# Six slots for rounded tiles and six for raw ones in place of four and eight

## The chip, the cores and the metric

The kernel runs on one core of one Trainium2 chip. The metric is the device time of one execution in microseconds (us), the median of several executions. The engines of a core are PE (matrix multiply, with PEld for its weight loads), DVE (vector), ACT (scalar), POOL and SP, which here issue transfers; 16 DMA engines move data between the device memory (HBM) and the on-chip memory (SBUF).

## What is computed

A layer of a graph network over 10,000 users and 10,000 items with 128 features, all in float32:

```python
def _L0_gnn_ref(user_feat, item_feat, adj, W_item, b_item, W_user, b_user):
    h = item_feat @ W_item.T + b_item
    b = user_feat @ W_user.T + b_user
    return jax.nn.relu(adj @ h + b)
h = jnp.maximum(_layernorm(x, axis=-1), 0.0)
x = x + _L0_gnn_ref(h, item_feat, adj, W_item, b_item, W_user, b_user)
```

`adj` is 10000 x 10000, so `adj @ h` is nearly all of the work and its 400 MB are nearly all of the traffic.

## The kernel before

The result is built transposed, users along the free axis. Users are cut into five groups of 2048 (the last has 1808), each with four PSUM banks of 512 columns. The 10,000 items are cut into 78 chunks of 128 and a rest of 16. For each group `g` and chunk `c` there is one raw tile of 128 items x 2048 users (1 MiB), 390 tiles in all, numbered n = 78 g + c.

PE multiplies in the format fp32r, so each float is split in two. ACT rounds the raw tile (`round_hi`, L382) into a slot of `hi_ring`; DVE subtracts that from the raw tile (`subtract_lo`, L496) and writes the low part over the raw tile itself, since `lo_ring` lies at the address of `a_ring`. PE then runs, for each of four banks, three matmuls (`tile`): low weights on hi (L795), high weights on hi (L796), high weights on lo (L802). The last L802 of a tile raises `chunk_used`. In group 0 the first tiles are rounded and subtracted in four or two parts (L390, L505), so that PE can begin early.

Three loops thus run over the same tiles on ACT, DVE and PE, and SP issues the loads (`load_tile`, L273). Two rings limit how far each may run ahead. `hi_ring` has S_SLOTS slots: ACT may round tile n when PE has used tile n - S_SLOTS (`slot_free`). `a_ring` has A_SLOTS slots: SP may load tile n when PE has used tile n - A_SLOTS:

```python
s, old = n % A_SLOTS, n - A_SLOTS
if old >= 0:
    sp.wait_ge(chunk_used[old % S_SLOTS], old // S_SLOTS + 1)
sp.dma_start(a_ring[:, s, 0:group_w(g)], adj_tiles[n, :, 0:group_w(g)]).then_inc(a_loaded[s], 16)
```

Everything on SP goes out in the order of the code: in group 0 the item features come in 13 pieces (`load_piece`, each for six chunks), and the item weights are applied on PE three chunks at a time (`h_trio`, L721); at chunk 30 of every group the left-over rows of 16 items are loaded in four transfers (L281). POOL issues the transfers of the user side on its own queue: `rows` (for the layer norm, L323), `y` (the values of x that are added at the end, called x loads here, L326, each when ACT has rounded a certain tile) and the stores (L343). The layer norm of the next group's rows, the rounding of its result and the emptying of the banks (`empty`, L630) are fixed among the tiles on DVE, ACT and PE by a table of chunk numbers.

Of the kernel before, what the change touches and what calls it, by code (L numbers as in the profile page):

```python
# [48 lines left out]

CHUNKS = N_ITEM // P  # L50
REM = N_ITEM - CHUNKS * P
A_SLOTS = 8
S_SLOTS = 4
PAIR = 2
ROWS_BLOCK = 64
REM_ROWS = 3 * REM + 2
# [13 lines left out]
PIECE_TILES = PIECE_TRIOS * TRIO  # L70
# [45 lines left out]
def bank_w(g, k):  # L116
    return LAST_BANK_W if g == GROUPS - 1 and k == ACC_BANKS - 1 else BANK_W
# [16 lines left out]
def group_w(g):  # L134
    return sum(bank_w(g, k) for k in range(ACC_BANKS))


def graph_layer(nc, adj_tiles, adj_rem, item_t, x_slices, x_t, mean_of, w_item_and_bias, w_user_t, b_user, out_t):
    with ExitStack() as ctx:
        def sb(name, shape, dt=F32):  # L140
            return ctx.enter_context(nc.sbuf_tensor(name, shape, dt))

        def sem(name):
            return ctx.enter_context(nc.semaphore(name))
# [8 lines left out]

        hi_ring = sb("hi_ring", [P, S_SLOTS, SLOT_W], F32R)
        h_hi = sb("h_hi", [P, CHUNKS, HID], F32R)
        h_lo = sb("h_lo", [P, CHUNKS, HID], F32R)
        ring_at = nc.sbuf_base
        a_ring = sb("a_ring", [P, A_SLOTS, SLOT_W])
        lo_ring = nc.alloc_sbuf_tensor_at("lo_ring", [P, A_SLOTS, SLOT_W], F32R, offset=ring_at)

# [42 lines left out]
        item_rem_loaded = sem("item_rem_loaded")  # L203
        a_loaded = [sem(f"a_loaded{s}") for s in range(A_SLOTS)]
        part_hi = sem("part_hi")
# [27 lines left out]
        lo_written = sem("lo_written")  # L233
        chunk_used = [sem(f"chunk_used{s}") for s in range(S_SLOTS)]
        acc_done = sem("acc_done")
# [21 lines left out]
        @block.sync  # L257
        def _(sp):

            def load_piece(piece):  # L260
                slot = piece % ITEM_SLOTS
                if piece >= ITEM_SLOTS:

                    sp.wait_ge(h_done, PIECE_TRIOS * (piece - ITEM_SLOTS + 1))
                sp.dma_start(items[:, slot, :], item_t[:, piece * PIECE_W:(piece + 1) * PIECE_W]).then_inc(item_loaded[slot], 16)

            def load_tile(g, c):
                n = g * CHUNKS + c
# [6 lines that stand above are left out]
            def load_rem(g):  # L275
                if g > 0:

                    sp.wait_ge(rem_lo_set, PAIR * g)
                for k in range(ACC_BANKS):
                    row, n = k % PAIR * ROWS_BLOCK, BANK_W  # L280
                    sp.dma_start(a_rem[row:row + REM_ROWS, k // PAIR, 0:n], adj_rem[g * ACC_BANKS + k, :, 0:n]).then_inc(rem_loaded, 16)  # L281

            def load_small():
                sp.dma_start(items_rem[:, :], item_t[:, CHUNKS * P:N_ITEM]).then_inc(item_rem_loaded, 16)
                sp.dma_start(wu[:, :], w_user_t).then_inc(user_loaded, 16)
                sp.dma_start(spread[:, :], mean_of).then_inc(spread_loaded, 16)
                sp.dma_start(bu[:, :], b_user).then_inc(user_loaded, 16)

            def store(k):
                sp.wait_ge(y_ready[k], GROUPS)  # L290
                sp.dma_start(out_t[GROUPS - 1, :, k, 0:bank_w(GROUPS - 1, k)], y[:, k, 0:bank_w(GROUPS - 1, k)]).then_inc(last_stored, 16)

            sp.dma_start(items[:, 0, 0:TRIO_W], item_t[:, 0:TRIO_W]).then_inc(item_first_loaded, 16)
            load_tile(0, 0)
            sp.dma_start(items[:, 0, TRIO_W:PIECE_W], item_t[:, TRIO_W:PIECE_W]).then_inc(item_loaded[0], 16)
            load_tile(0, 1)
            load_tile(0, 2)
            load_piece(1)
            for c in range(3, A_SLOTS):
                if c == PIECE_TILES:  # L300
                    load_piece(2)
                load_tile(0, c)
            for g in range(GROUPS):
                for c in range(CHUNKS):
                    if g == 0 and c == SMALL_AFTER:
                        load_small()
                    if c == REM_AFTER:
                        load_rem(g)
                    if g == 0 and c % PIECE_TILES == 0 and 2 <= c // PIECE_TILES < PIECES - 1:
                        load_piece(c // PIECE_TILES + 1)  # L310
                    if g > 0 or c >= A_SLOTS:
                        load_tile(g, c)
            for k in range(ACC_BANKS):
                store(k)
            sp.wait_ge(last_stored, 16 * ACC_BANKS)
# [48 lines left out]
        def _(act):  # L364
# [7 lines left out]
            def slot_free(g, c):  # L372
                n = g * CHUNKS + c
                if n >= S_SLOTS:

                    act.wait_ge(chunk_used[n % S_SLOTS], n // S_SLOTS)

            def round_hi(g, c):
                n, cols = g * CHUNKS + c, slice(0, group_w(g))
                tile_there(g, c)  # L380
                slot_free(g, c)
                nc.scalar.copy(hi_ring[:, n % S_SLOTS, cols], a_ring[:, n % A_SLOTS, cols]).then_inc(hi_written, 1)  # L382

# [502 lines left out]
```

## Time and profile before

| | |
|---|---|
| median of 3 runs | 1091.55 us (1091.31 to 1091.62) |
| profiled execution | 1091.64 us, of which the span is 1089.8 us |
| PE busy | 1084.4 us (100%), 4952 matmuls |
| DVE busy | 989.2 us (91%) |
| ACT busy | 776.2 us (71%) |
| DMA | 422.98 MB, mean 388 GB/s |

The span runs from the first to the last instruction. Busy times add up what an engine did; they don't say what was late. For that one reads who waited for whom, and the chain of work that ended last. A load's "time to landing" runs from its issue on SP to its last byte, and so holds the time in which it stands behind earlier transfers.

### The profile page before, as it was taken

What the parts mean: (1) busy time and instruction counts of PE and PEld (TensorE: products, weight loads), DVE (VectorE), ACT (ScalarE), POOL (GpSimd) and SP (SyncE); (2) the same over time, 40 slices, a digit from 0 to 9 for tenths busy, and PEclk for the clock granted to TensorE, in tenths of its full rate; (3) what the DMA queues carried; (4) which work ended last, traced back from release to release, by engine and by line L of the source; (5) the groups of instructions that cost most, each with busy time, mean ns of one, the idle gap of its engine ahead of it and who ended that gap; (6) DMA issues with size and microseconds to landing.
All of it is one profiled execution on the core that took longest, in us unless ns stands there. A gap on an engine that the chain in (4) does not pass through costs nothing.

```text
span 1089.8 us, 12092 instructions
## 1 busy us (share of the span) xinstructions
PE 1084.4 (100%) x4952; PEld 900.4 (83%) x4952; DVE 989.2 (91%) x640; ACT 776.2 (71%) x492; POOL 33.7 (3%) x67
## 2 busy tenths in 40 slices
PE   9999999999999999999999999999999999999998
PEld 7888888788888888888888888888888888888887
DVE  7989999999899998898999988989999889899986
ACT  6767777667777776677777766777777667777764
POOL 0000000000000000000000000000000000000000
PEclk9999999999999999999999999999999999999999
DMA  9999999999999999999999999999999999999994
GB/s 387 416 425 407 424 426 375 372 358 410 410 399 407 379 400 388 376 415 400 400 395 390 399 380 357 424 413 394 403 387 399 363 364 413 385 414 393 384 346 149
DMA packets 65193, 422.98 MB, mean 388 GB/s; under 512 B 7977, under 2 KB 8778, under 8 KB 25202
## 3 DMA queue, kind: packets, MB, share of 16 engines
q1 hardware_dynamic: 60386, 407.61, 93.3%
q0 software_dynamic: 4608, 14.46, 4.3%
q8 instruction: 39, 0.64, 0.2%
q14 instruction: 16, 0.13, 0.0%
q10 hardware_dynamic: 144, 0.13, 0.0%
HBM read 417.04 MB, written 5.12 MB: 387 GB/s over the span
## 4 chain that ended last, share of the span: by engine, by line
PE 99%; DVE 0%; DMA 0%; ACT 0%; DVEq 0%; issue 0%
PE acc L795 32%; PE acc L802 32%; PE acc L796 32%; PE acc L721 2%; PE acc L762 0%; PE acc L765 0%; PE acc L763 0%; PE acc L754 0%; DMA wi_bi<-in_w_item_and_bias 0%; PE acc L776 0%; PE acc L706 0%; DVE y L630 0%; DVE lo_ring L505 0%; ACT hi_ring L390 0%; PE acc L740 0%; PE acc L746 0%
## 5 line engine op out<-in xcount | busy, mean ns | idle before, releaser
L382 ACT CAST hi_ring<-a_ring 128x2048 fp32r<-128x2048 f32 (+1 forms) x378 | 708.3, 1874 | 289.8 <-PE acc L802 266.2
L496 DVE TENSOR_TENSOR lo_ring<-a_ring,hi_ring 128x2048 fp32r<-128x2048 f32 (+1 forms) x378 | 840.7, 2234 | 78.8 <-ACT hi_ring L382 76.5
L795 PE MATMUL acc<-hi_ring,h_lo 128*128 128x512 f32 (+1 forms) x1560 | 604.5, 387 | 0.0
L802 PE MATMUL acc<-lo_ring,h_hi 128*128 128x512 f32 (+1 forms) x1560 | 599.9, 385 | 0.2 <-DVE lo_ring L505 0.2
L796 PE MATMUL acc<-hi_ring,h_hi 128*128 128x512 f32 (+1 forms) x1560 | 600.0, 385 | 0.0
L795 PEld LDWEIGHTS acc<-hi_ring,h_lo 128*128 128x128 f32 x1560 | 293.2, 188 | 59.7 <-issue 2.7
L802 PEld LDWEIGHTS acc<-lo_ring,h_hi 128*128 128x128 f32 x1560 | 292.9, 188 | 59.5 <-DVE lo_ring L505 0.8
L796 PEld LDWEIGHTS acc<-hi_ring,h_hi 128*128 128x128 f32 x1560 | 293.1, 188 | 57.8 <-issue 0.7
L505 DVE TENSOR_TENSOR lo_ring<-a_ring,hi_ring 128x1024 fp32r<-128x1024 f32 (+1 forms) x28 | 28.7, 1068 | 2.3 <-ACT hi_ring L390 2.3
L390 ACT CAST hi_ring<-a_ring 128x1024 fp32r<-128x1024 f32 (+1 forms) x28 | 24.5, 925 | 6.6 <-DMA a_ring<-in_adj_tiles 6.6
L326 POOL DMA_DIRECT2D y<-in_x_t x20 | 10.8, 542 | 530.0 <-ACT hi_ring L382 530.0
L721 PEld LDWEIGHTS acc<-wi_bi,items 128*128 128x128 f32 x156 | 21.9, 196 | 2.9 <-DMA wi_bi<-in_w_item_and_bias 0.9
L721 PE MATMUL acc<-wi_bi,items 128*128 128x128 f32 x156 | 22.4, 281 | 0.6 <-DMA wi_bi<-in_w_item_and_bias 0.6
L323 POOL DMA_DIRECT2D rows<-in_x_slices x20 | 10.9, 543 | 276.2 <-DVE normed_t L619 215.7
L523 DVE TENSOR_TENSOR h_full<-acc,wi_bi 128x384 f32<-128x384 f32 x25 | 13.8, 552 | 4.6 <-PE acc L721 4.4
L630 DVE SCALAR_TENSOR_TENSOR y<-acc,y 128x512 f32<-128x512 f32 (+1 forms) x20 | 12.7, 672 | 4.2 <-PE acc L802 4.2
L619 DVE STREAM_TRANSPOSE normed_t<-rows 128x512 f32<-128x512 f32 (+1 forms) x20 | 14.0, 700 | 0.7
L534 DVE TENSOR_TENSOR h_lo<-h_full,h_hi 128x384 fp32r<-128x384 f32 x25 | 13.8, 550 | 0.0
L403 ACT CAST h_hi<-h_full 128x384 fp32r<-128x384 f32 x25 | 12.7, 507 | 1.5 <-DVE h_full L523 1.5
L612 DVE SCALAR_TENSOR_TENSOR rows<-rows,stat 128x512 f32<-128x512 f32 (+1 forms) x20 | 13.5, 673 | 0.0
L580 DVE TENSOR_TENSOR rows<-rows,acc 128x512 f32<-128x512 f32 (+1 forms) x20 | 13.3, 667 | 0.0
L587 DVE TENSOR_REDUCE stat<-normed_t 128x16 f32<-128x512 f32 (+1 forms) x20 | 13.3, 666 | 0.0
(55 smaller groups left out, 153.9 us busy)
## 6 DMA issues: line engine op xcount, KB each, us to landing
a_ring<-in_adj_tiles SPq DMA_DIRECT2D x312, 1024.0 KB, 7.6
a_ring<-in_adj_tiles SPq DMA_DIRECT2D x78, 904.0 KB, 6.8
rows<-in_x_slices POOLq DMA_DIRECT2D x19, 256.0 KB, 6.9
y<-in_x_t POOLq DMA_DIRECT2D x19, 256.0 KB, 6.9
items<-in_item_t SPq DMA_DIRECT2D x12, 384.0 KB, 11.1
out_t<-y POOLq DMA_DIRECT2D x16, 256.0 KB, 7.8
a_rem<-in_adj_rem SPq DMA_DIRECT2D x20, 100.0 KB
out_t<-y SPq DMA_DIRECT2D x3, 256.0 KB, 2.4
```

What stands on the lines that cost most here:

```text
L382: nc.scalar.copy(hi_ring[:, n % S_SLOTS, cols], a_ring[:, n % A_SLOTS, cols]).then_inc(hi_written, 1)
L390: nc.scalar.copy(hi_ring[:, r, cols], a_ring[:, s, cols]).then_inc(part_hi if part < parts - 1 else hi_written, 1)
L496: nc.vector.tensor_tensor(lo_ring[:, s, cols], a_ring[:, s, cols], hi_ring[:, r, cols], ALU.subtract).then_inc(lo_written, 1)
L505: nc.vector.tensor_tensor(lo_ring[:, s, cols], a_ring[:, s, cols], hi_ring[:, r, cols], ALU.subtract).then_inc(part_lo if part < parts - 1 ...
L523: nc.vector.tensor_tensor(h_full[:, trio % H_BANKS, :, :], h_banks[trio % H_BANKS][:, 0:TRIO_W].rearrange("p (c d) -> p c d", d=HID), bi.u ...
L534: nc.vector.tensor_tensor(h_lo[:, trio * TRIO:(trio + 1) * TRIO, :], h_full[:, trio % H_BANKS, :, :], h_hi[:, trio * TRIO:(trio + 1) * TRI ...
L612: nc.vector.scalar_tensor_tensor(out=rows[:, b, :], in0=rows[:, b, :], scalar=0.0, in1=inv[:, b].unsqueeze(2).broadcast_to(wide(b)), op0=A ...
L619: nc.vector.transpose(normed_t[:, 0:n, :], rows[:, b, :]).then_inc(normed_t_ready, 1)
L721: last = nc.tensor.matmul(out, items[:, slot, at:at + P], wi, start=(m == 0 or (trio, m) == (0, 1)), stop=True, skip_group_check=True)
L795: nc.tensor.matmul(acc[k][:, 0:bank_w(g, k)], h_lo[:, c, :], hi, start=(c == 0), stop=False, skip_group_check=True)
L796: nc.tensor.matmul(acc[k][:, 0:bank_w(g, k)], h_hi[:, c, :], hi, start=False, stop=False, skip_group_check=True)
L802: last = nc.tensor.matmul(acc[k][:, 0:bank_w(g, k)], h_hi[:, c, :], lo, start=False, stop=(c == CHUNKS - 1), skip_group_check=True)
```

## The change

A_SLOTS goes from 8 to 6 and S_SLOTS from 4 to 6; the SBUF that both rings take together stays twelve slots. The load of item piece 2, which stood between tiles 5 and 6 in SP's opening, is written behind the opening's loop, which now ends at tile 5.

```diff
-A_SLOTS = 8
-S_SLOTS = 4
+A_SLOTS = 6
+S_SLOTS = 6
...
             for c in range(3, A_SLOTS):
-                if c == PIECE_TILES:
-                    load_piece(2)
                 load_tile(0, c)
+            load_piece(2)
             for g in range(GROUPS):
```

On SP, at the opening (the first row is item piece 2, the rows behind it are tiles 6 and up, the last row is piece 3), there stood before:

```order
L265 DMA items<-in_item_t 128x768 [waits h_done]
L273 DMA a_ring<-in_adj_tiles 128x2048 x2
L273 DMA a_ring<-in_adj_tiles 128x2048 [waits chunk_used0]
L273 DMA a_ring<-in_adj_tiles 128x2048 [waits chunk_used1]
L273 DMA a_ring<-in_adj_tiles 128x2048 [waits chunk_used2]
L273 DMA a_ring<-in_adj_tiles 128x2048 [waits chunk_used3]
L265 DMA items<-in_item_t 128x768 [waits h_done]
```

On SP at the same place there stands now:

```order
L265 DMA items<-in_item_t 128x768 [waits h_done]
L273 DMA a_ring<-in_adj_tiles 128x2048 [waits chunk_used0]
L273 DMA a_ring<-in_adj_tiles 128x2048 [waits chunk_used1]
L273 DMA a_ring<-in_adj_tiles 128x2048 [waits chunk_used2]
L273 DMA a_ring<-in_adj_tiles 128x2048 [waits chunk_used3]
L273 DMA a_ring<-in_adj_tiles 128x2048 [waits chunk_used4]
L273 DMA a_ring<-in_adj_tiles 128x2048 [waits chunk_used5]
L265 DMA items<-in_item_t 128x768 [waits h_done]
```

The order of the transfers is the same; tiles 6 and 7 have got a wait, and each later tile waits for a tile that is two younger.

On ACT, in the first tiles of group 0 (each tile in two halves, tiles 4 to 8), there stood before:

```order
L390 CAST hi_ring<-a_ring 128x1024 [waits chunk_used0,a_loaded4]
L390 CAST hi_ring<-a_ring 128x1024
L403 CAST h_hi<-h_full 128x384 [waits h_summed]
L390 CAST hi_ring<-a_ring 128x1024 [waits chunk_used1,a_loaded5]
L390 CAST hi_ring<-a_ring 128x1024
L390 CAST hi_ring<-a_ring 128x1024 [waits chunk_used2,a_loaded6]
L390 CAST hi_ring<-a_ring 128x1024
L403 CAST h_hi<-h_full 128x384 [waits h_summed]
L390 CAST hi_ring<-a_ring 128x1024 [waits chunk_used3,a_loaded7]
```

On ACT at the same place there stands now:

```order
L389 CAST hi_ring<-a_ring 128x1024 [waits a_loaded4]
L389 CAST hi_ring<-a_ring 128x1024
L402 CAST h_hi<-h_full 128x384 [waits h_summed]
L389 CAST hi_ring<-a_ring 128x1024 [waits a_loaded5]
L389 CAST hi_ring<-a_ring 128x1024
L389 CAST hi_ring<-a_ring 128x1024 [waits chunk_used0,a_loaded0]
L389 CAST hi_ring<-a_ring 128x1024
L402 CAST h_hi<-h_full 128x384 [waits h_summed]
L389 CAST hi_ring<-a_ring 128x1024 [waits chunk_used1,a_loaded1]
```

The order is the same; the wait for a free rounded slot is now for the tile six back in place of four. PE's and DVE's instructions keep their order too. Line numbers from L299 on are lower by one after the change.

## Rows read from the trace of the kernel before

**Rows 1.** Page: busy time of each engine, and the chain by engine.
```profile
PE 1084.4 (100%) x4952; PEld 900.4 (83%) x4952; DVE 989.2 (91%) x640; ACT 776.2 (71%) x492; POOL 33.7 (3%) x67
...
PE 99%; DVE 0%; DMA 0%; ACT 0%; DVEq 0%; issue 0%
```

**Rows 2.** Waits, whole run: who <- whom, us in total, times, longest.
```profile
ACT hi_ring L382 <- PE acc L802: 266.2, 336, 2.8
...
ACT hi_ring L382 <- DMA a_ring<-in_adj_tiles: 23.1, 25, 2.6
...
PE acc L802 <- DVE lo_ring L505: 0.2, 1, 0.2
```

**Rows 3.** Waits of SP's DMA queue, whole run.
```profile
SPq L273 <- PE acc L802: 907.4, 381, 4.8
```

**Rows 4.** Timeline of PE, group 3, first L802 of tiles 253, 262: start, length.
```profile
729.31 0.39 PE L802 MATMUL acc<-lo_ring,h_hi 128*128 128x512 f32 x1
...
753.79 0.39 PE L802 MATMUL acc<-lo_ring,h_hi 128*128 128x512 f32 x1
```

**Rows 5.** Windows: length, busy us of PE, PEld, DVE, ACT, POOL, PEclk, DMA share, GB/s.
```profile
0.00:20.00 20.00, 18.20 (x81) 15.49 (x82) 13.28 (x20) 12.88 (x19) 0.41 (x5) 1.00 0.91 371
20.00:60.00 40.00, 40.00 (x193) 33.48 (x192) 35.68 (x32) 29.09 (x26) 1.74 (x3) 1.00 1.01 420
...
100.00:220.00 120.00, 120.00 (x566) 99.19 (x565) 115.11 (x91) 89.83 (x67) 5.66 (x11) 1.00 0.99 399
...
436.00:653.00 217.00, 217.00 (x960) 179.06 (x959) 198.00 (x115) 156.11 (x90) 6.47 (x12) 1.00 1.00 395
```

**Rows 6.** L273's loads issued in 12-46, 120-220, 236-452, 452-669, 669-886, 886-1066 us.
```profile
DMA to landing us min/median/max: 13.0/15.9/17.9
...
DMA to landing us min/median/max: 5.6/8.3/11.0
...
DMA to landing us min/median/max: 4.7/7.4/9.8
...
DMA to landing us min/median/max: 4.7/7.1/9.0
...
DMA to landing us min/median/max: 5.8/7.8/10.5
...
DMA to landing us min/median/max: 5.2/6.8/8.3
```

**Rows 7.** Chain in order of time, group 0: start, length, what.
```profile
53.72 0.67 PE acc L721 x6
62.60 0.67 PE acc L721 x6
```

**Rows 8.** Timelines of SP's queue and of POOL, 728 to 760 us.
```profile
737.58 1.74 SPq L281 DMA_DIRECT2D a_rem<-in_adj_rem  x4
739.93 19.37 SPq L273 DMA_DIRECT2D a_ring<-in_adj_tiles  x8
...
739.48 0.54 POOL L326 DMA_DIRECT2D y<-in_x_t  x1 [32.08 <-ACT hi_ring L382]
```

**Rows 9.** Line L273, windows of one load each: issue, then time to landing.
```profile
L273 SPq DMA_DIRECT2D a_ring<-in_adj_tiles x1: 351/351/351, 739.9 to 739.9; - x1
...
DMA to landing us min/median/max: 10.5/10.5/10.5
...
L273 SPq DMA_DIRECT2D a_ring<-in_adj_tiles x1: 328/328/328, 810.9 to 810.9; - x1
...
DMA to landing us min/median/max: 9.4/9.4/9.4
```

**Rows 10.** Timelines of ACT and DVE, 745 to 762 us.
```profile
750.87 1.92 ACT L382 CAST hi_ring<-a_ring 128x2048 fp32r<-128x2048 f32 x1 [0.80 <-PE acc L802]
...
749.66 0.68 DVE L580 TENSOR_TENSOR rows<-rows,acc 128x512 f32<-128x512 f32 x1
...
752.82 2.29 DVE L496 TENSOR_TENSOR lo_ring<-a_ring,hi_ring 128x2048 fp32r<-128x2048 f32 x1 [0.27 <-ACT hi_ring L382]
```

## The prediction

> **What bounds the kernel now.** The first view to read is the busy time of each engine and the chain that ended last: PE is busy in 1084.4 of 1089.8 us and holds 99% of the chain, DVE is at 91%, ACT at 71% [rows 1]. "Busy" alone would not prove it, since matmul ends are modelled, so the second view is who waited for whom. PE waited 0.2 us for a rounded tile in the whole run; ACT waited 266.2 us for PE to free a rounded slot, and 23.1 us for a raw tile to land [rows 2]. The DMA queue's own waits say what holds the loads: 907.4 us of waiting on the last L802 of an old tile, that is, on PE freeing a raw slot [rows 3]. The third view is PE's timeline: from 729.31 to 753.79 lie nine tiles, 2.72 us each [rows 4]. PE thus consumes tiles at a fixed pace, and everything in front of it (a load, 1.92 us of ACT, 2.29 us of DVE [rows 10]) needs only to be there in time. A change of slots can therefore give PE next to nothing; it can only make a tile late.
>
> **How a raw slot is held.** A raw slot is filled by a load, read by ACT and DVE, overwritten by DVE with the low part, and freed by PE's last L802 of that tile. So the load of tile n starts when PE ends tile n-8 before the change, n-6 after it. That is a head start shorter by two tiles, 2 x 2.72 = 5.4 us. The DMA engines have little left over: they move 395 GB/s in the steady groups and 420 GB/s where they are the limit [rows 5].
>
> **More rounded slots.** The two added hi slots remove ACT's wait for PE: a tile may be rounded six tiles ahead instead of four. On the path this is worth nothing, since PE did not wait for ACT. What it does is to hand the wait on: ACT will start a tile when it lands, and the landing is what is late next. ACT's 266.2 us [rows 2] then turn into waits for DMA, which cost nothing by themselves. The Trainium skill, "Perfetto Trace Analysis", section "Identifying Performance Opportunities", says that a gap that keeps coming back on the engine that ought to be saturated can mean that there is not enough SBUF for the next tile. The repeated gap here is ACT's, not PE's; read for PE the rule finds no gap, and the trace agrees with its 0.2 us. Read for ACT it would promise a gain, which the sum doesn't contain.
>
> **The first 120 us.** SP issues the same transfers in the same order; the item piece ahead of tile 6 keeps its place. Only the moment of issue moves. The loads issued from 12 to 46 us took 13.0 to 17.9 us to land (first line of [rows 6]), while the shortest of the run took 4.7 (its third line), at 420 GB/s: they stand in line for the DMA engines. Issued 5.4 to 5.9 us later (group 0 runs 8.88 us for three tiles [rows 7]) they still have at least 13.0 - 5.9 = 7.1 us, more than 4.7, so the line never runs empty and each tile lands when it lands now. The two loads that had no wait (tiles 6 and 7) now wait for tiles 0 and 1, with 13 us of line ahead of them: nothing. The items pieces, the small loads and the left-over rows queue on SP behind the tile loads and move with them; each still goes out ahead of the same tile and so lands ahead of it. From 120 to 220 us the loads take 8.3 us in the middle [rows 6] and DVE is busy in 115.11 of 120 us [rows 5], so a late landing there can't be made up fast. I bound this at 0 to 1 us and take 0, because ACT waited for a landing only 25 times in the whole run [rows 2].
>
> **The steady groups.** Here PE sets the pace and the loads arrive in it, so a load issued at a given time takes what a load issued then takes now; it only carries a tile that is needed 5.4 us sooner. The sum goes by one place, the worst: SP sends the left-over rows at 737.58, POOL an x load at 739.48, and SP a tile load at 739.93 [rows 8], which lands 10.5 us later [rows 9]. Before, that is tile 264 (tile 30 of group 3). After, the same release carries tile 262, whose first L802 runs at 753.79 [rows 4]. Room: 753.79 - 739.93 = 13.86 us, less 1.92 of ACT, 2.29 of DVE, and three hand-overs of 0.03 each (ACT ends at 750.87 + 1.92 = 752.79, DVE starts at 752.82 [rows 10]), which leaves **9.55 us for the load**. Against this room stand the longest loads of groups 1 to 4: 9.8, 9.0, 10.5 and 8.3 us; the medians are 6.8 to 7.8 (last four lines of [rows 6]). So the usual tile has 2 us to spare and a few don't:
> - the load at 739.93: 10.5 - 9.55 = 0.95 us. The tiles behind it are as late, but PE has then been moved already, so each burst is paid once.
> - the longest load of group 1 took 9.8 [rows 6]: 0.25 us.
> - the load at 810.9 took 9.4 [rows 9]. It fits alone; with one side job of DVE of 0.68 us (as at 749.66 [rows 10]) just ahead it is 0.55 late. The same for group 2: 9.0 + 0.68 - 9.55 = 0.15. In group 4 tiles are 1808 wide, everything shrinks by 12%, room 8.4 (an estimate from the width) against 8.3: 0 alone, 0.5 with a DVE job. Together 1.2 us if the job always lies in the way, 0 if never; I take half, 0.6.
>
> POOL's x loads go out on ACT's count of rounded tiles, so they slide with ACT. Before, ACT starts a tile when PE frees the one four back; after, when a load issued 5.4 us earlier lands, which is 0.7 us sooner at 4.7 us and 2.4 us later at 7.8. Such a slide changes which tile a burst meets, not how many bytes it has; I price it at nothing and let the range carry it. The stores and row loads of POOL hang on DVE's end of a group and its transposes, which follow PE's pace as now.
>
> Sum: 0.95 + 0.25 + 0.6 = **1.8 us**, as short waits of PE. They don't lower its clock in my reckoning: the granted clock is 1.00 (2.4 GHz) even over the first 20 us, in which PE was busy for only 18.20 [rows 5]. Group 4's end gives nothing back, its last loads are issued long before.
>
> Against the profiled execution's 1091.64 us this is 1093.4; the median of the three timed runs is 1091.55, 0.09 below it, which is within the rounding of the sum. Bounds of the unknown: the bursts may fall together more or less than in this one trace. From below 0 (no burst passes the room). Above: 16 x loads and four group changes follow after group 0, 20 bursts; if each came 0.6 us too late, halfway between none and the worst seen, that is 12 us.
>
> **The rivals.**
> - *Nothing is late.* The bursts stay under 9.55 us, or a stall of PE thins the queue enough for the next. For it: in groups 2 and 4 no load takes over 9.0 us [rows 6]. Against: 10.5 at a place where left-over rows and an x load fall together, as the program makes them do in every group. Time 1091.4 to 1092.1.
> - *The raw ring is too short for every burst (slower).* Place: the x loads and the group changes of groups 1 to 4. Deciding point: the load's time at the bursts. In this trace the peaks differ from 8.3 to 10.5 between groups that do the same. If the changed kernel peaks at 10.5 in all groups, or its loads take 1 us more because fewer are queued, a load near 9 to 9.5 becomes late too. Price: 4 x loads in each of 4 groups at 0.5 us (half of the 0.95) = 8 us, with a range of 4 to 12: 1099.6, from 1095.5 to 1104. Against it: loads in the steady groups keep coming at 395 GB/s with 6.8 to 7.8 us from issue to landing, that is with under three tiles outstanding (7.8 / 2.72 = 2.9), which six slots still allow. The Trainium skill, "DMA: Bandwidth & Descriptors", section "Bandwidth", says that between HBM and SBUF a core is held to about 358 GB/s. By it, 1 MiB would take 2.93 us (an estimate from that figure), longer than PE's pace, DMA would be the limit all along and every slot taken away would show. The measured 395 to 420 GB/s contradicts that, so it adds no chance.
> - *Faster.* PE was idle 20 - 18.20 = 1.8 us in the first 20 us [rows 5], for ramp-up. If the shorter raw line let the first items or tiles through sooner, up to all of this comes back: 1089.8. Against it: the transfers of the first 12 us are issued at the same times, and the order is the same; and 1.8 us would still lie within 0.2%. For more, PE's own pace of 2.72 us a tile would have to change, for which no row speaks.
>
> **How the numbers follow.** A measurement of this kernel tells about 0.2% (2.2 us) from no change. Chances: the forecast (0.6 to 4 us of waits) 0.50; nothing late 0.20; every burst late 0.25; faster 0.05. Of the forecast's half, 0.33 lies under 2.2 us and 0.17 above, since 1.8 sits close to the line. Of the 0.05 I count 0.02 as under 2.2 us and 0.03 beyond. So the same: 0.20 + 0.33 + 0.02 = 0.55; slower: 0.17 + 0.25 = 0.42; faster 0.03. The range reaches from 1091.0, which leaves out most of the faster case, to 1099, in the middle of the slower rival, which leaves out some 0.12.
>
> **What would show it.** In the changed kernel's profile ACT's wait for PE falls from 266 us to a few tens and its wait for DMA rises to over 100; the load's median stays within 6.5 to 8.5 us in groups 1 to 4; DVE's wait for ACT rises; PE shows a handful of waits for DVE's low part, in groups 1 and 3 above all, each under 1.2 us and right behind x loads; the tile landings before 100 us stand where they stand now. Wrong would be: PE waits in most x loads (the slower rival), PE waits in the first 100 us (the line ran empty), loads that take over 9 us in the middle, or no PE wait at all.

## The result, and the profile after

The changed kernel takes 1095.38 us in the median of 14 runs (1092.84 to 1098.60), the kernel before 1091.62 us in 14 runs (1091.31 to 1092.46): the ratio is 1.0036, 95% interval 1.0029 to 1.0043. It is slower by 3.8 us, 0.36%, and its times scatter over 5.8 us in place of 1.2. The profiled execution took 1094.47 us, span 1092.7: 2.8 us more than the profiled one of before.

The page's first part (busy us, share, instructions) and its chain by engine, of the kernel after:

```profile
PE 1086.4 (99%) x4952; PEld 899.0 (82%) x4952; DVE 984.6 (90%) x640; ACT 775.4 (71%) x492; POOL 33.7 (3%) x67
...
PE 94%; DMA 3%; DVE 2%; ACT 1%; issue 0%; DVEq 0%; SPq 0%
```

PE's share of the chain falls from 99% [rows 1] to 94%: DMA, DVE and ACT now have links in it. Line numbers are lower by one: L801 is L802 of before, L794 is L795, L495 is L496, L381 is L382.

Who waited for whom in the whole run after (us, times, longest):

```profile
ACT hi_ring L381 <- DMA a_ring<-in_adj_tiles: 291.6, 337, 3.7
...
DVE lo_ring L495 <- ACT hi_ring L381: 85.2, 119, 2.8
...
PEld acc L801 <- DVE lo_ring L495: 4.0, 9, 0.8
...
PE acc L801 <- DVE lo_ring L495: 1.0, 3, 0.4
```

And a line of the same view before:

```profile
PEld acc L802 <- DVE lo_ring L505: 0.8, 2, 0.6
```

ACT's wait of 266.2 us for PE [rows 2] is gone altogether; in its place stand 291.6 us for landings. That costs nothing by itself (experiment 2 has it without a loss). What costs is the third line: nine times PE's weight load for L801 stood waiting for the low part of a tile, 4.0 us together. Before, it waited for a low part only in the first 15 us of the run, in the tiles that are cut in parts (L505); after, that wait is there too (L504, 1.4 us).

The loads of L273 after, issued in 12 to 46, 120 to 220, and in groups 1 to 4 (236 to 452, 452 to 669, 669 to 888, 888 to 1070 us), as in [rows 6]:

```profile
DMA to landing us min/median/max: 8.5/10.1/13.3
...
DMA to landing us min/median/max: 5.1/7.2/8.4
...
DMA to landing us min/median/max: 6.4/7.5/10.1
...
DMA to landing us min/median/max: 6.4/7.2/9.7
...
DMA to landing us min/median/max: 5.5/7.4/9.9
...
DMA to landing us min/median/max: 4.4/5.9/8.9
```

The first line shows the opening: loads that took 13.0 to 17.9 us now take 8.5 to 13.3, since they are issued later into the same line. Where they land hardly moves: compared tile by tile, the first forty land within 0.4 us of where they landed before. In groups 1 to 4 the medians are 5.9 to 7.5 (before 6.8 to 7.8) and the longest 8.9 to 10.1 (before 8.3 to 10.5): a load takes what it took.

One of the waits, in group 1 (tile 30). POOL's and SP's issues, then the timeline of PE, ACT and DVE (start, length):

```profile
307.95 0.54 POOL L325 DMA_DIRECT2D y<-in_x_t  x1 [31.13 <-ACT hi_ring L381]
...
309.92 1.58 SPq L281 DMA_DIRECT2D a_rem<-in_adj_rem  x4
312.26 17.36 SPq L273 DMA_DIRECT2D a_ring<-in_adj_tiles  x7
...
322.04 0.39 PE L801 MATMUL acc<-lo_ring,h_hi 128*128 128x512 f32 x1
322.39 1.91 ACT L381 CAST hi_ring<-a_ring 128x2048 fp32r<-128x2048 f32 x1 [2.07 <-DMA a_ring<-in_adj_tiles]
322.72 0.39 PE L801 MATMUL acc<-lo_ring,h_hi 128*128 128x512 f32 x1
324.33 4.72 DVE L495 TENSOR_TENSOR lo_ring<-a_ring,hi_ring 128x2048 fp32r<-128x2048 f32 x2 [1.69 <-ACT hi_ring L381]
326.68 0.19 PEld L801 LDWEIGHTS acc<-lo_ring,h_hi 128*128 128x128 f32 x1 [0.82 <-DVE lo_ring L495]
326.68 0.50 PE L801 MATMUL acc<-lo_ring,h_hi 128*128 128x512 f32 x1 [0.40 <-DVE lo_ring L495]
327.48 0.40 PE L801 MATMUL acc<-lo_ring,h_hi 128*128 128x512 f32 x1
```

POOL's x load goes out at 307.95, the left-over rows at 309.92, the tile's load at 312.26. It lands 10.1 us later (the line stands in the last section), ACT starts at 322.39, 0.02 behind the landing, DVE at 324.33, and PE's first L801 of this tile at 326.68. PE's rhythm of one L801 in 0.68 us (322.04, 322.72) would have had it 0.56 us earlier; the weight load, which runs ahead of its matmul, had been waiting 0.82 us. So the weight loads' 4.0 us are more than what PE lost.

The same wait in groups 1 to 4 by itself (windows 236 to 452, 452 to 669, 669 to 888, 888 to 1086 us; there was none from 20 to 236):

```profile
PEld acc L801 <- DVE lo_ring L495: 1.0, 2, 0.8
...
PEld acc L801 <- DVE lo_ring L495: 0.6, 2, 0.4
...
PEld acc L801 <- DVE lo_ring L495: 1.5, 3, 0.8
...
PEld acc L801 <- DVE lo_ring L495: 0.9, 2, 0.7
```

Not every one of the nine comes from a long load. Tile 3 of group 3, whose load was issued at 672.7, landed after 7.8 us, with ACT and DVE as follows:

```profile
680.50 1.92 ACT L381 CAST hi_ring<-a_ring 128x2048 fp32r<-128x2048 f32 x1 [0.52 <-DMA a_ring<-in_adj_tiles]
...
683.19 1.28 DVE L629 SCALAR_TENSOR_TENSOR y<-acc,y 128x512 f32<-128x512 f32 x2
684.39 6.68 DVE L495 TENSOR_TENSOR lo_ring<-a_ring,hi_ring 128x2048 fp32r<-128x2048 f32 x3
```

ACT was done at 682.42, but DVE first emptied two banks (L629) and began the subtraction 1.97 us later. In four of the nine waits DVE had such side jobs ahead of the tile: here, at tile 56 of groups 1 and 3 (loads of 8.0 and 8.9 us, DVE 1.5 and 1.2 us behind ACT) and at tile 7 of group 4 (8.5 and 0.5). The other five had none: loads of 9.5 to 10.1 us, and one of 8.9 in group 4. By place, two waits stand at tiles 29 and 30, behind the left-over rows (1.2 us), two at tile 56 (0.9), and five at tiles 3 to 7, behind the change of group (1.9).

### The profile page after: what moved, and what is told of

Read it like the earlier page. It is cut to its first block, busy times and chain, and to the rows that moved or that the text cites. A ratio compares the mean times of both kernels' runs of the same rounds, so it can differ in the third digit from the quotient of the medians.

```text
span 1092.7 us, 12090 instructions
## 1 busy us (share of the span) xinstructions
PE 1086.4 (99%) x4952; PEld 899.0 (82%) x4952; DVE 984.6 (90%) x640; ACT 775.4 (71%) x492; POOL 33.7 (3%) x67
## 4 chain that ended last, share of the span: by engine, by line
PE 94%; DMA 3%; DVE 2%; ACT 1%; issue 0%; DVEq 0%; SPq 0%
PE acc L801 30%; PE acc L794 30%; PE acc L795 30%; DMA a_ring<-in_adj_tiles 3%; PE acc L720 1%; DVE lo_ring L495 1%; ACT hi_ring L381 1%; DVE lo_ring L504 0%; PE acc L761 0%; PE acc L764 0%; PE acc L762 0%; PE acc L753 0%; PE acc L775 0%; ACT hi_ring L389 0%; DVE y L629 0%
## 5 line engine op out<-in xcount | busy, mean ns | idle before, releaser
L495 DVE TENSOR_TENSOR lo_ring<-a_ring,hi_ring 128x2048 fp32r<-128x2048 f32 (+1 forms) x378 | 836.0, 2233 | 89.4 <-ACT hi_ring L381 85.2
L381 ACT CAST hi_ring<-a_ring 128x2048 fp32r<-128x2048 f32 (+1 forms) x378 | 707.8, 1873 | 292.7 <-DMA a_ring<-in_adj_tiles 291.6
L794 PE MATMUL acc<-hi_ring,h_lo 128*128 128x512 f32 (+1 forms) x1560 | 604.2, 387 | 0.0
L801 PE MATMUL acc<-lo_ring,h_hi 128*128 128x512 f32 (+1 forms) x1560 | 601.0, 385 | 1.2 <-DVE lo_ring L495 1.0
L795 PE MATMUL acc<-hi_ring,h_hi 128*128 128x512 f32 (+1 forms) x1560 | 599.9, 385 | 0.0
L801 PEld LDWEIGHTS acc<-lo_ring,h_hi 128*128 128x128 f32 x1560 | 292.7, 188 | 64.1 <-DVE lo_ring L495 4.0
L794 PEld LDWEIGHTS acc<-hi_ring,h_lo 128*128 128x128 f32 x1560 | 292.9, 188 | 59.4 <-issue 3.0
L795 PEld LDWEIGHTS acc<-hi_ring,h_hi 128*128 128x128 f32 x1560 | 293.0, 188 | 58.0 <-issue 0.7
L504 DVE TENSOR_TENSOR lo_ring<-a_ring,hi_ring 128x1024 fp32r<-128x1024 f32 (+1 forms) x28 | 28.7, 1065 | 2.7 <-ACT hi_ring L389 2.6
L629 DVE SCALAR_TENSOR_TENSOR y<-acc,y 128x512 f32<-128x512 f32 (+1 forms) x20 | 12.6, 670 | 5.0 <-PE acc L801 5.0
L402 ACT CAST h_hi<-h_full 128x384 fp32r<-128x384 f32 x25 | 12.7, 507 | 1.1 <-DVE h_full L522 1.1
L579 DVE TENSOR_TENSOR rows<-rows,acc 128x512 f32<-128x512 f32 (+1 forms) x20 | 13.3, 667 | 0.0
L586 DVE TENSOR_REDUCE stat<-normed_t 128x16 f32<-128x512 f32 (+1 forms) x20 | 13.3, 666 | 0.0
```

The source lines that it names most:

```text
L495: nc.vector.tensor_tensor(lo_ring[:, s, cols], a_ring[:, s, cols], hi_ring[:, r, cols], ALU.subtract).then_inc(lo_written, 1)
L504: nc.vector.tensor_tensor(lo_ring[:, s, cols], a_ring[:, s, cols], hi_ring[:, r, cols], ALU.subtract).then_inc(part_lo if part < parts - 1 ...
L794: nc.tensor.matmul(acc[k][:, 0:bank_w(g, k)], h_lo[:, c, :], hi, start=(c == 0), stop=False, skip_group_check=True)
L795: nc.tensor.matmul(acc[k][:, 0:bank_w(g, k)], h_hi[:, c, :], hi, start=False, stop=False, skip_group_check=True)
L801: last = nc.tensor.matmul(acc[k][:, 0:bank_w(g, k)], h_hi[:, c, :], lo, start=False, stop=(c == CHUNKS - 1), skip_group_check=True)
```

## The experiments

Ratios are against the kernel before, on the same chip. Times are medians; waits and loads are those of one profiled execution each.

**1. Only the raw half of the change.** The changed kernel with four rounded slots:

```diff
-S_SLOTS = 6
+S_SLOTS = 4
```

> Six raw slots, and four rounded ones as before: the raw half of the change alone. Theory A (the raw ring is what costs; the two more rounded slots do nothing): the loss of the changed kernel is here in full, 1094.5 to 1096.5 us, with PE waiting for DVE's low part in a handful of bursts. Rival B (ACT, let run six tiles ahead and no longer paced by PE, moves POOL's x loads against SP's loads, and that makes the bursts): most of the loss is gone, 1091.5 to 1092.5 us.

Measured: 1095.41 us (1094.13 to 1099.01), ratio 1.0036 (1.0024 to 1.0048), the same as the whole change. Its waits (us, times, longest):

```profile
ACT hi_ring L381 <- DMA a_ring<-in_adj_tiles: 264.4, 300, 3.3
...
ACT hi_ring L381 <- PE acc L801: 30.9, 36, 1.7
...
PEld acc L801 <- DVE lo_ring L495: 5.8, 12, 0.9
```

PE waits as in the changed kernel, twelve times in this execution, and ACT waits for landings in nearly the same amount with four rounded slots as with six. The loss comes from the raw ring; the two added rounded slots neither cost nor give. Rival B falls as far as it hangs on them. ACT follows the landings in this run too; whether that alone costs is the question of the next.

**2. One raw slot less.** The kernel before with seven and five:

```diff
-A_SLOTS = 8
-S_SLOTS = 4
+A_SLOTS = 7
+S_SLOTS = 5
```

> Seven raw slots and five rounded ones. Theory A: the room for a load is 9.55 + 2.72 = 12.27 us, the longest loads seen in groups 1 to 4 took 10.5, so PE never waits: 1091.3 to 1092.1 us. Rival B (ACT running ahead is what costs): about half of the loss stays, 1093 to 1094 us.

Measured: 1091.70 us (1091.32 to 1092.43), ratio 1.0001 (0.9992 to 1.0009): no change. Its waits, and the loads of group 2, the longest (452 to 669 us):

```profile
ACT hi_ring L382 <- DMA a_ring<-in_adj_tiles: 268.2, 317, 3.6
...
PEld acc L802 <- DVE lo_ring L496: 0.5, 2, 0.3
...
DMA to landing us min/median/max: 5.6/7.4/10.1
```

ACT waits for landings here too, 268.2 us, and the loads are as long as before: by group the medians are 6.5 to 7.7 us, the longest 8.4 to 10.1. With a room of 12.27 us they are in time: PE's weight load waits 0.5 us in all, at tiles 25 and 26 of group 0 and nowhere in groups 1 to 4. So it isn't ACT's waiting for the DMA engines that costs, and for this kernel the loss begins between seven slots and six.

**3. A rounded slot taken away.** The kernel before with three:

```diff
-S_SLOTS = 4
+S_SLOTS = 3
```

> Eight raw slots and three rounded ones. ACT may start a tile when PE has freed the one three back: 13.86 - 3 x 2.72 = 5.70 us before PE needs it, less 4.31 for ACT, DVE and the hand-overs leaves 1.39 us. Theory A (rounded slots aren't what limits): two side jobs of DVE of 0.68 us just fit, so 1091.5 to 1093 us. If rounded slots mattered at all for PE, taking one away costs several us: 1095 or more.

Measured: 1093.70 us (1093.14 to 1094.69), ratio 1.0018 (1.0009 to 1.0027). That is above the 1093 that was expected. The wait of PE's weight loads:

```profile
PEld acc L802 <- DVE lo_ring L496: 2.5, 7, 0.9
```

Three rounded slots are short too, by seven small waits; the four that were there before are enough, and a fifth or sixth gives nothing (experiment 1). The times scatter over 1.6 us, not 5.8. Four of the seven waits stand at tile 3 of groups 1 to 4, where DVE empties two banks ahead of the subtraction (L630, 1.28 us, as L629 in the section above), and the longest at tile 59 of group 0, behind five small instructions of the layer norm (1.8 us). That speaks for side jobs of DVE at fixed places and against the landings; no run tested it.

**4. One raw slot less again.** The changed kernel with five and seven:

```diff
-A_SLOTS = 6
-S_SLOTS = 6
+A_SLOTS = 5
+S_SLOTS = 7
```

> Five raw slots and seven rounded ones (the item piece 2 goes out ahead of tile 5 in place of tile 6). Theory A: the room for a load is 9.55 - 2.72 = 6.83 us, less than the median load of 7.1 to 7.8 us, so PE waits all over the steady groups, until its own waiting has thinned the line: I expect 20 bursts at 1 to 3 us, 1111 to 1150 us. If the loss came from elsewhere (two rare coincidences of left-over rows and x loads), it would grow by no more than a few us: under 1102.

Measured: 1146.74 us (1144.19 to 1153.46), ratio 1.0514 (1.0490 to 1.0537). Its waits, and the loads of groups 1 and 2 (236 to 452 and 452 to 669 us):

```profile
PEld acc L801 <- DVE lo_ring L495: 71.2, 104, 2.0
...
PE acc L801 <- DVE lo_ring L495: 31.8, 58, 1.6
```

```profile
DMA to landing us min/median/max: 4.7/7.1/11.1
...
DMA to landing us min/median/max: 4.8/7.2/10.8
```

The medians of 7.1 and 7.2 us are now above the room of 6.83 us, and PE waits 104 times (in an execution of 1153.46 us, the longest of the four). The medians are about as before; single loads are longer, up to 11.1 us. From seven slots to five the loss runs 0.1, 3.8, 55 us, as the room of 12.3, 9.55, 6.8 us passes through the spread of the loads.

**5. Without the x loads of groups 1 to 4**, on the changed kernel:

```diff
                     pool.wait_ge(hi_written, g * CHUNKS + X_AT + k * BODY)
-                    load_x(g, k)
+                    if g == 0:
+                        load_x(g, k)
...
-                dve.wait_ge(x_loaded, 16 * ACC_BANKS * (g + 1))
+                dve.wait_ge(x_loaded, 16 * ACC_BANKS)
+                if g > 0:
+                    dve.wait_ge(stored, g * (16 * ACC_BANKS))
```

> The changed kernel (six and six) without the x loads of groups 1 to 4: their 4 x 4 transfers of 256 KB are left out, so the output of those groups adds the wrong values; DVE waits for the stores before it writes there instead. Theory A1 (the loss is the bursts in which POOL's x loads stand ahead of tile loads): the PE waits at tiles 28 to 31 and 54 to 57 of a group vanish, those at the group changes (tiles 3 to 8, stores and sums) stay, 1092.2 to 1093.3 us. Rival C (the tile loads are late by chance, by HBM or the DMA engines, whatever POOL sends): 1094.5 to 1096.5 us as before.

Measured: 1093.15 us (1092.12 to 1096.58), ratio 1.0017 (1.0008 to 1.0026). The wait of PE's weight loads (L804 is L801 here):

```profile
PEld acc L804 <- DVE lo_ring L496: 1.5, 6, 0.3
```

2.2 of the 3.8 us are gone, and the longest wait is 0.3 us. What stays in this execution, at 1092.22 us one of the fastest of the eleven, is small: 0.6 us in group 0 and 0.9 in groups 1 to 4, of which 0.8 stand behind the changes of group (windows 260 to 285 and 905 to 920 us). So more than half of the loss needs the x loads; rival C falls as the only cause.

**6. The x loads spread.** The same bytes, nine tiles apart:

```diff
-BODY = 12
+BODY = 9
```

> The changed kernel with the four x loads of a group nine tiles apart in place of twelve: at tiles 14, 23, 32, 41 in place of 14, 26, 38, 50. None then goes out within two tiles of the left-over rows (SP sends them with tile 30, when ACT is near tile 27), nor near the row loads from tile 53 on. Theory A1: the same bytes, but the bursts no longer add up, so the waits at tiles 28 to 31 and 54 to 57 shrink or vanish: 1092.5 to 1094 us. If the sum of bytes counted and not their coincidence, nothing changes: 1094.5 to 1096.5 us.

Measured: 1095.39 us (1094.21 to 1096.46), ratio 1.0034 (1.0021 to 1.0048): no gain, against the expectation. Its wait:

```profile
PEld acc L801 <- DVE lo_ring L495: 5.3, 12, 1.1
```

Loads of up to 10.4 us still stand in group 2. In group 1 the x load goes out at 299.57 and the left-over rows at 309.92; the tile loads issued at 306.8 (ahead of the rows) and 312.3 (behind them) take:

```profile
DMA to landing us min/median/max: 6.9/6.9/6.9
...
DMA to landing us min/median/max: 10.0/10.0/10.0
```

The x load is 10.35 us ahead of the rows here, in place of 1.97 in the changed kernel, and the rows still bring the load to 10.0 us. Four tiles are thus not apart enough. A line drains by about 0.3 us a tile (last section), so part of the x load's delay may still have been there; but the loads rise by 3 us behind the rows alone, and why they rise by more here than in experiment 8 is not shown.

**7. The left-over rows earlier**, at tile 24 in place of 30 in all groups:

```diff
-REM_AFTER = 30
+REM_AFTER = 24
```

> The changed kernel with the left-over rows (four transfers of 100 KB) sent with tile 24 in place of tile 30, so between two x loads; all else as in the changed kernel. Theory A1: the waits at tiles 28 to 31 vanish, those at 54 to 57 and at the group changes stay: about a third of the loss less, 1093.5 to 1095 us. If the left-over rows have no part in it: 1094.5 to 1096.5 us.

Measured: 1095.64 us (1094.66 to 1097.70), ratio 1.0037 (1.0024 to 1.0049): no gain. But the waits of PE's weight loads, in the whole run and in the window 80 to 100 us alone, show where. Behind them the time to landing of the load that goes out behind the left-over rows of group 0, at 65.7 us:

```profile
PEld acc L801 <- DVE lo_ring L495: 4.4, 8, 2.0
...
PEld acc L801 <- DVE lo_ring L495: 2.9, 3, 2.0
...
DMA to landing us min/median/max: 12.7/12.7/12.7
```

2.9 of the 4.4 us fall into group 0, where the changed kernel's profile had no wait: there the item pieces share the line, and the left-over rows at tile 24 put a load of 12.7 us into it. In groups 1 to 4 1.5 us remain, of 4.0.

**8. The left-over rows earlier in groups 1 to 4 alone:**

```diff
-                    if c == REM_AFTER:
+                    if c == (REM_AFTER if g == 0 else 24):
```

> As e7_rem_early, but group 0 keeps its left-over rows at tile 30; only groups 1 to 4 send theirs with tile 24. In e7's profile PE waited 2.9 us (weight loads) around tile 24 of group 0, where the changed kernel waits nothing, and 1.5 us in groups 1 to 4, where the changed kernel waits 4.0. Theory A2 (e7 hid a gain in groups 1 to 4 behind a loss in group 0): 1093 to 1094.3 us. If the place of the left-over rows doesn't matter and e7's profile showed chance: 1094.5 to 1096.5 us.

Measured: 1093.53 us (1092.85 to 1098.73), ratio 1.0020 (1.0012 to 1.0028). Its wait:

```profile
PEld acc L801 <- DVE lo_ring L495: 1.3, 5, 0.3
```

The gain was there and hidden: half of the loss is gone with no byte less moved. In group 1 the rows now go out at 294.32, 17 us behind one x load (277.30) and 15 ahead of the next (309.48). The tile loads issued at 291.2 (ahead of the rows) and 296.7 (behind them) take:

```profile
DMA to landing us min/median/max: 6.5/6.5/6.5
...
DMA to landing us min/median/max: 8.2/8.2/8.2
```

The rows still lengthen the load, but to less than the room.

**9. Without the left-over rows in groups 1 to 4:**

```diff
-                    if c == REM_AFTER:
+                    if g == 0 and c == REM_AFTER:
...
-                    act.wait_ge(rem_loaded, (g + 1) * (16 * ACC_BANKS))
+                    act.wait_ge(rem_loaded, 16 * ACC_BANKS)
```

> The changed kernel without the left-over rows' transfers in groups 1 to 4 (4 x 4 transfers of 100 KB are left out, so those groups use group 0's left-over rows and their output is not the reference's). Theory A1 (every burst counts, whoever sends it): the waits at tiles 28 to 31 vanish, as without x loads: 1093 to 1094.3 us. If only POOL's transfers count: 1094.5 to 1096.5 us.

Measured: 1093.55 us (1092.37 to 1095.71), ratio 1.0017 (1.0009 to 1.0026). Its wait:

```profile
PEld acc L801 <- DVE lo_ring L495: 2.2, 7, 0.6
```

Leaving the rows out gives as much as moving them. SP's own small transfers count as POOL's do. The loads issued from 304 to 324 us, where the rows and an x load meet in group 1 of the changed kernel (up to 10.1 us there), with the rows alone (experiment 5) and with the x load alone (this one):

```profile
DMA to landing us min/median/max: 5.7/6.9/7.6
...
DMA to landing us min/median/max: 6.2/6.7/7.6
```

Either alone stays 2 us under the room; it takes both.

None of these arrangements beats the kernel before, in which PE waits for no tile after its first 15 us: its trace leaves nothing that more slots could give back.

## Why the prediction held, and where its sum fell short

**The bound.** Right: PE alone sets the time, a slot can only make a tile late, and every us lost is a wait of PE for a low part. In the profiled execution the nine tiles at which it waited came 2.9 us later than PE's rhythm, which is what the whole span is longer.

**More rounded slots are worth nothing.** Right, and shown by experiment 1: the raw half alone gives 1.0036, the whole change 1.0036. The expected trade, ACT's wait for PE into one for landings, is there, and went further than foreseen: "a few tens" of the old wait were to remain, none did, and "over 100" of the new one became 291.6 us.

**The first 120 us.** Right for the profile of the changed kernel: no wait of PE from 20 to 236 us, landings where they were, and loads shorter by the head start that they lost, 13.0 to 17.9 against 8.5 to 13.3. From 120 to 220 us I took 0 of 0 to 1; it was 0. It is not so in every execution: the profiles of experiments 1, 5, 6 and 9 (six slots) and 2 (seven) have waits of PE's weight loads at tiles 25 and 26 of group 0, at 83 to 88 us, 0.2 to 0.7 us together.

**The room of 9.55 us.** Right. In the place shown above PE's first L801 runs 326.68 - 312.26 = 14.42 us after the load's issue, where the sum had 13.86: 0.56 late for a load of 10.1, which is 10.1 - 9.55. But it is the room of a tile with no side job of DVE ahead of it. The sum knew such jobs as one of 0.68 us, at half their price; they held DVE up by 0.5 to 2.0 us and made four of the nine waits. Experiments 2 and 4 move the room by one tile's 2.72 us each way and get no loss and 55 us.

**The places.** Half right. Groups 1 and 3 hold 2.5 of the 4.0 us, as foreseen, but of the single places only tile 56 of group 3 (the load of 810.9 in the sum, late by side jobs of DVE) came. The left-over rows together with an x load made waits, in groups 1 and 2 in the profiled execution rather than at tile 30 of group 3, where the sum had laid 0.95 us and none came. These two are 1.2 of the 4.0 us in this execution; in the medians of experiment 8 this meeting is about half of the loss (1.8 us). "Right behind x loads" fits four of the nine waits only. The other five follow the changes of group. The sum had one burst of that kind, group 1's load of 9.8 us, where none came, and left out another that the trace of before has: group 3's, a load issued at 679.8,

```profile
DMA to landing us min/median/max: 9.7/9.7/9.7
```

which is 0.1 us above the room; the changed kernel waits there, at tile 7 of group 3.

**The sum.** This is the term that was too small: 1.8 us foreseen, 2.8 in the profiled execution, 3.8 in the median. Two things were missing in it. First, a stop costs more than the lateness of the tile: in the place above the second L801 stands 327.48 - 326.68 = 0.80 us behind the first, where the rhythm is 0.68, so PE loses 0.12 us more in starting again. Added up over the starts of L801 in the nine tiles, this is 1.1 of the 2.9 us; the lateness of the tiles is the other 1.8. That these are the 1.8 us of the sum is luck in part, since they came at other places. Second, the sum was read from one trace of before, in which the loads of four bursts took 9.4 to 10.5 us. How bursts fall differs from run to run; the profiled execution of the raw half alone had twelve waits and 5.8 us. With the room inside the spread of the loads, one trace gave the kind of loss, and its size only to a factor of two. By the prediction's own line of 2.2 us "the same", its likelier outcome at 0.55, didn't come: the result fell where it had laid 0.17, above that line inside its own case. (Two small terms were also 0.02 us too high: 9.4 + 0.68 - 9.55 is 0.53, and 9.0 + 0.68 - 9.55 is 0.13.)

**The rivals.** "Nothing is late" was wrong for six slots and right for seven. The slower rival (every burst late, 8 us, from 1095.5 us) didn't come, though the time lies at its edge: only four of the sixteen x loads made PE wait in the profiled execution. "Faster" fell. The rule of the Trainium skill, "Perfetto Trace Analysis", section "Identifying Performance Opportunities", on a gap that comes back on the engine that ought to be saturated was read rightly for PE: with no gap there, added rounded slots gave nothing.

**What stays open.** With the x loads or the left-over rows left out, or the rows moved, 1.5 to 2 us remain in the median. The profiled executions of these runs are among their fastest and show less. Most of their waits follow the group changes, but the runs with stores moved or left out weren't made, and why single runs go up to 1098.7 us wasn't settled.

## What to carry to other kernels

To size a ring of buffers that are held from a load to the last reader, take from the trace the time from a slot's release to the first use of its next content, subtract the work between landing and use, with the side jobs that can stand ahead of it, and set what is left against the longest loads, not the median; one slot more or less moves it by one period. A ring is long enough when the longest burst fits, and past that it gives nothing; an upstream engine's waits, however long, don't show which ring is short, only the waits of the engine that sets the time do. Where the room ends inside the spread of the loads, small transfers that are sent close together cost time, and moving one of them can give back as much as leaving it out (experiments 8 and 9), though not every move does (experiment 6).

## What the runs showed of the hardware

A line of loads that has formed drains slowly. The time to landing in the kernel after, for the last load ahead of the burst shown above (issued at 304.1 us), the load of 312.3, the next one and the fourth behind it:

```profile
DMA to landing us min/median/max: 6.6/6.6/6.6
...
DMA to landing us min/median/max: 10.1/10.1/10.1
...
DMA to landing us min/median/max: 9.8/9.8/9.8
...
DMA to landing us min/median/max: 8.9/8.9/8.9
```

From 10.1 us the loads shorten by 0.3 from one to the next (9.8, 9.5, 9.2, 8.9). They are issued 2.72 us apart, at PE's pace, so they land about 2.4 us apart; at 426 GB/s, the most that a slice of this run's page shows, 1 MiB takes 2.46 us. To wear off 3 us the line thus needs ten tiles, nearly the twelve that lie between two x loads, and bursts that come nearer than that add up. I had priced each as if it stood for itself.

Small transfers cost the line more than their bytes. Between the first two of these lines lie two more loads (three periods of 2.72 us), an x load of 256 KB and four transfers of 100 KB. The time to landing rises by 3.5 us, and 3 x 0.3 = 0.9 us drained meanwhile, so they held the line for 4.4 us, where 0.67 MB at 420 GB/s would take 1.6. This is one place; how much of it belongs to which transfer, or to something else on the DMA engines, was not measured apart (experiments 5 and 9 have each alone, in lines that are shorter to begin with).

PE needs about 0.12 us to find its rhythm again after a stop of half a us. In each of the nine tiles the four L801s are spread wider than the rhythm, by 0.04 to 0.16 us in all. The first matmul behind the stop is longer (0.50 us in place of 0.39), and its weight load starts together with it (both at 326.68) and not ahead of it; that this is the reason is a reading of the two lines, not a test. The mean granted clock of that execution was 1.00 (2.4 GHz), as before.
